# First token loads moved to GpSimd's queue, first weights in four long-row transfers

## The chip, the cores and the metric

The kernel runs on all 8 cores of one Trainium2 chip, one program with its own share of the tokens on each core. The time of a run is the device time of the slowest core in microseconds (us). Engines are called PE (TensorE), DVE (VectorE), ACT (ScalarE), POOL (GpSimd) and SP (SyncE) in rows of the profile.

## The reference, cut to what matters

```python
# x: (1, 8192, 2048), D = 2048, H = 8192
i, f, g = x @ Wi.T, x @ Wf.T, x @ Wg.T
a = exp(log_sigmoid(f))
b = silu(i) * (1.0 - a)
h = linear_scan(a, b)                       # h[s] = a[s] * h[s-1] + b[s]
xg = h * silu(g)
y = xg * rsqrt(mean(xg**2) + 1e-5) * w_norm
x = layernorm(x + y @ Wo.T)
# feed forward with ternary weights
xq = activation_quant(rms_norm(x))
p = silu(xq @ sign(W_g).T) * (xq @ sign(W_u).T)
x = layernorm(x + p @ sign(W_d).T)
```

## The kernel before, in words

Each core owns 1024 tokens and recomputes 128 tokens ahead of them (TW = 1152), so that the scan can start from zero without the other cores. Weights and tokens come in as float32 and are cast on the chip.

The first layer runs over 16 tiles of 128 output columns (the variable `e`). For one tile TensorE forms f, i and g for all tokens by 16 steps over chunks of 128 input columns (`c`); the weights of the tile are in WT, the cast tokens of chunk `c` in XB. Tile 0 is special, since its data arrive while it runs. Its loop goes chunk by chunk: for each chunk f, i and g together, 8 matmuls (L353, L355 and L357 twice, L361, L363). It waits for `s_c0` (ScalarE's weight casts, L837, one quarter of the weights for four chunks) and for `v_x` (VectorE's cast of the chunk from XS to XB, L567). The tiles after it run with all of XB in place, from weights that are staged two loads to a matrix.

All loads are issued by SyncE, in the order of its program: three small constants (L271 to L273), then four times three weight quarters (L276, 512 of 2048 columns of each matrix's tile 0, into W0) and four token chunks (L280, 128 rows of 4608 bytes, into XS). After these come the staging loads (L293): 512 KB each into the four slots of STG, in a fixed order f, g, i, wo for tile 1, then the same for the next, each waiting until its slot has been emptied by the cast of the load four places earlier. The first four (two halves of f, two of g for tile 1) wait for nothing.

When tile 0's f is done, ScalarE takes tanh into TH (L843), VectorE forms A (L582) and casts the f weights of tile 1 (L577), and with that TensorE begins tile 1. From there TensorE has work all along: fifteen more tiles, the output projection, the quantized feed-forward part in products of 8 matmuls (L481) and the down projection (L528), whose results VectorE adds up (L809).

Of the kernel before, what the change touches and what calls it, by code (L numbers as in the profile page):

```python
# [7 lines left out]
F32 = mybir.dt.float32  # L8
# [6 lines left out]
D = 2048  # L15
T = 1024
WIN = 128
TW = WIN + T
H = 8192
NC_ = D // 128  # L20
# [50 lines left out]
def ends_block(i):  # L71

    return (i + 3) % NB == 0
# [25 lines left out]
def emptied(load):  # L99

    return STAGED[:load + 1].count(STAGED[load])
# [21 lines left out]
def build_nc():  # L123
    nc = bass.Bass("TRN2", target_bir_lowering=False)

    xt = nc.dram_tensor("xt", [NC_, 128, TW], F32, kind="ExternalInput").ap()
    xn = nc.dram_tensor("xn", [T, D], F32, kind="ExternalInput").ap()
    wf = nc.dram_tensor("wf", [NC_, 128, D], F32, kind="ExternalInput").ap()
    wi = nc.dram_tensor("wi", [NC_, 128, D], F32, kind="ExternalInput").ap()
    wg = nc.dram_tensor("wg", [NC_, 128, D], F32, kind="ExternalInput").ap()  # L130
# [7 lines left out]
    out = nc.dram_tensor("out", [T, D], F32, kind="ExternalOutput").ap()  # L138

    ctx = ExitStack()  # L140
    with ctx:
        def sem(name):
            return ctx.enter_context(nc.semaphore(name))


        cin = sem("const_in")
        x_in = [sem(f"x_in{c}") for c in range(NC_)]
        w_first = [sem(f"w_first{q}") for q in range(4)]
# [18 lines left out]
        s_c0 = sem("s_c0")  # L167
# [10 lines left out]
        def at(name, shape, dtype, offset):  # L178
            return nc.alloc_sbuf_tensor_at(name, shape, dtype, offset=base + offset)
# [38 lines left out]

        r2 = r1 + 81920
        XS = at("XS", [128, NC_ * TW], F32, r2)  # L220
        W0 = [at(f"W0{j}", [128, D], F32, r2 + 73728 + 8192 * j) for j in range(3)]
        Y = at("Y", [128, NT * D], BF16, r2)
        XQ = at("XQ", [128, NT * D], F16, r2)
        r3 = r2 + 32768
# [38 lines left out]
        def x2(t):  # L263
            return X2[:, t * D:(t + 1) * D]
# [3 lines left out]


        def sync_program(sync):  # L270
            sync.dma_start(out=IDB[:], in_=idb_in[:, :]).then_inc(cin, 16)  # L271
            sync.dma_start(out=IDF[:], in_=idf_in[:, :]).then_inc(cin, 16)
            sync.dma_start(out=WN[:], in_=wn_in[:, :]).then_inc(cin, 16)  # L273
            for q in range(4):
                for j, src in enumerate((wf, wi, wg)):
                    sync.dma_start(out=W0[j][:, 512 * q:512 * q + 512],  # L276
                                   in_=src[0, :, 512 * q:512 * q + 512]
                                   ).then_inc(w_first[q], 16)
                for c in range(4 * q, 4 * q + 4):
                    sync.dma_start(out=XS[:, c * TW:(c + 1) * TW],  # L280
                                   in_=xt[c]).then_inc(x_in[c], 16)

            def stage(load, src):

                if load >= SLOTS:
                    before = STAGED[load - SLOTS]
                    if before == "x":
                        sync.wait_ge(v_x1, 2 * emptied(load - SLOTS))
                    elif before == "v":
                        sync.wait_ge(v_free, emptied(load - SLOTS))  # L290
                    else:
                        sync.wait_ge(s_free, emptied(load - SLOTS))
                sync.dma_start(out=STG[load % SLOTS][:], in_=src).then_inc(w[load % SLOTS], 16)  # L293

            def cols(h):
                return slice(HALF * h, HALF * h + HALF)

            for e in range(NC_):
                if e + 1 < NC_:
                    for h in range(2):  # L300
                        stage(L_F[e + 1, h], wf[e + 1, :, cols(h)])
                    for h in range(2):
                        stage(L_G[e + 1, h], wg[e + 1, :, cols(h)])
                    for h in range(2):
                        stage(L_I[e + 1, h], wi[e + 1, :, cols(h)])
                for h in range(2):
                    stage(L_WO[e, h], wo[e * 128:(e + 1) * 128, cols(h)])
            for t in range(NT):
                for h in range(2):
                    stage(L_X[t, h], xn[t * 128:(t + 1) * 128, cols(h)])  # L310

            def signs(i, part):
                src = fg if i % 2 == 0 else fu
                stage(L_A[i, part], src[2 * (i // 2 + 1) + part // 2, :, cols(part % 2)])

            def down(j, h):
                stage(L_WD[j, h], fd[j * 128:(j + 1) * 128, cols(h)])

            for part in (0, 2):
                for i in (-2, -1):  # L320
                    signs(i, part)
                    signs(i, part + 1)
            for j in (0, 1):
                down(j, 0)
                down(j, 1)
            for i in (0, 1):
                for part in range(4):
                    signs(i, part)
            for i in range(NW):
                if ends_block(i):  # L330
                    down(i + 2, 0)
                    down(i + 2, 1)
                if i + 2 < NW:
                    signs(i + 2, 0)
                    signs(i + 2, 1)
                if not ends_block(i):
                    down(i + 2, 0)
                if i + 2 < NW:
                    signs(i + 2, 2)
                if not ends_block(i):  # L340
                    down(i + 2, 1)
                if i + 2 < NW:
                    signs(i + 2, 3)
            for t in range(NT):
                sync.wait_ge(s_out, t + 1)
                sync.dma_start(out=out[t * 128:(t + 1) * 128, :],
                               in_=x2(t)).then_inc(stored, 16)
            sync.wait_ge(stored, 16 * NT)


        def tensor_program(tensor):
# [478 lines left out]

        def scalar_program(scalar):
            scalar.preload_act_table_set("silu_and_others")
            scalar.wait_ge(cin, 48)
            for q in range(4):
                scalar.wait_ge(w_first[q], 48)
                for j in range(3):
                    scalar.copy(WT[0][j][:, 512 * q:512 * q + 512],  # L837
                                W0[j][:, 512 * q:512 * q + 512]).then_inc(s_c0, 1)
            for e in range(NC_):
                scalar.wait_ge(pe_f, e + 1)  # L840
                if e >= 1:
# [179 lines left out]

        with nc.Block() as blk:
            blk.sync(sync_program)
            blk.tensor(tensor_program)
            blk.vector(vector_program)
            blk.scalar(scalar_program)
# [6 lines left out]
def _get_nc():  # L1033
    if "nc" not in _NC_CACHE:
        _NC_CACHE["nc"] = build_nc()
    return _NC_CACHE["nc"]
# [34 lines left out]
```

## Time and profile before

| | |
|---|---|
| time of the runs, median (lowest to highest) | 1821.65 us (1817.91 to 2073.32) |
| profiled execution | 1819.29 us |
| its span on the slowest core, 6 | 1817.7 us |
| spans of the other cores | 1810.4 to 1817.0 us |
| TensorE busy | 1731.4 us, 95% |
| VectorE busy | 1066.3 us, 59% |
| ScalarE busy | 760.0 us, 42% |
| mean DMA rate | 163 GB/s |

The span runs from the first to the last instruction of a core; the profiled execution's time lies 1.6 us above it. All rows and times below are of core 6 in that execution, counted from the start of its span.

### The profile page before, as it was taken

To read this page: it belongs to the slowest core of one execution; us is meant where nothing else is said; L and a number is where in the kernel's file an instruction comes from. 1 tells how busy PE (TensorE), PEld (TensorE's weight loads), DVE (VectorE), ACT (ScalarE), POOL (GpSimd) and SP (SyncE) were. 2 spreads that over 40 slices of the span, in tenths; PEclk is the share of its full clock that TensorE was granted. 3 is DMA by queue.
4 is the path that set the end of the run, shared out by engine and by line. 5 is a ranking of instruction groups with operands and counts; after the bars stand their busy time and mean duration, and the time that the engine had idled before them with its cause. 6 is when DMAs were issued, how large, how long until landed. Compare 5 with 4: busy or idle time off the path is not lost.

```text
span 1817.7 us, 25575 instructions; the slowest of 8 cores (1810.4 to 1817.7 us)
## 1 busy us (share of the span) xinstructions
PE 1731.4 (95%) x8368; PEld 794.5 (44%) x8368; DVE 1066.3 (59%) x1530; ACT 760.0 (42%) x905; POOL 0.2 (0%) x4
## 2 busy tenths in 40 slices
PE   3899999999988999999999999999999999999984
PEld 1344444444443444444444444444444444444431
DVE  1443344335765757667566675656757566575767
ACT  1343333331326363533636336263352634526333
POOL 0000000000000000000000000000000000000000
PEclk8899999999998999999999999999999999999998
DMA  8665655541226463744627356373563745537423
GB/s 230 214 207 185 186 187 185 188 159 47 70 84 218 139 209 107 241 127 152 207 90 250 124 165 199 94 244 121 178 185 100 234 131 186 174 105 232 128 95 148
DMA packets 80912, 296.42 MB, mean 163 GB/s; under 512 B 9232, under 2 KB 9360, under 8 KB 79760
## 3 DMA queue, kind: packets, MB, share of 16 engines
q1 hardware_dynamic: 80784, 294.79, 50.8%
q8 instruction: 71, 1.16, 0.3%
q14 instruction: 57, 0.47, 0.1%
HBM read 286.37 MB, written 8.39 MB: 162 GB/s over the span
## 4 chain that ended last, share of the span: by engine, by line
PE 84%; DVE 6%; issue 4%; DMA 2%; SPq 2%; ACT 1%; DVEq 0%; ACTq 0%
PE PS L481 41%; PE PS L528 23%; PE PS L355 6%; PE PS L357 6%; PE PS L361 3%; PE PS L363 3%; PE PS L353 2%; DVE X L642 1%; DVE X L809 1%; DMA XS<-xt 1%; DMA STG<-fu 1%; SPq L280 1%; DVE AM L658 1%; SPq L276 1%; PE PS L400 1%
## 5 line engine op out<-in xcount | busy, mean ns | idle before, releaser
L528 PE MATMUL PS<-WD,P 128*128 128x512 bf16 x2048 | 451.6, 381 | 22.0 <-DVE X L809 19.5
L809 DVE SCALAR_TENSOR_TENSOR X<-PS,RS,X 128x512 f32<-128x512 f32 x512 | 373.1, 748 | 41.7 <-PE PS L528 8.9
L528 PEld LDWEIGHTS PS<-WD,P 128*128 128x128 bf16 x2048 | 198.0, 98 | 275.6 <-issue 56.9
L878 ACT ACTIVATE A<-STG 128x1024 f16<-128x1024 f32 x256 | 265.9, 1051 | 81.2 <-DMA STG<-fu 50.9
L481 PE MATMUL PS<-XQ,A 128*128 128x512 f16 x992 | 234.8, 379 | 0.0
L481 PE MATMUL PS<-XQ,S 128*128 128x512 f16 x992 | 234.3, 379 | 0.0
L481 PE MATMUL PS<-BT,A 128*128 128x512 f16 x992 | 234.2, 379 | 0.0
L952 ACT COPY PS<-PS 128x512 f32<-128x512 f32 x62 | 35.4, 570 | 412.4 <-PE PS L481 411.6
L355 PE MATMUL PS<-XB,WT 128*128 128x512 bf16 x512 | 198.5, 388 | 0.0
L357 PE MATMUL PS<-XB,WT 128*128 128x512 bf16 x512 | 198.2, 387 | 0.0
L481 PEld LDWEIGHTS PS<-XQ,A 128*128 128x128 f16 x992 | 97.2, 98 | 117.7 <-issue 1.1
L481 PEld LDWEIGHTS PS<-XQ,S 128*128 128x128 f16 x992 | 97.1, 98 | 117.0
L481 PEld LDWEIGHTS PS<-BT,A 128*128 128x128 f16 x992 | 97.1, 98 | 117.0
L353 PE MATMUL PS<-XB,WT 128*128 128x128 bf16 x512 | 113.6, 222 | 35.0 <-DVE XB L567 32.4
L878 ACT ACTIVATE WD<-STG 128x1024 bf16<-128x1024 f32 x128 | 134.7, 1056 | 5.4 <-DMA STG<-fd 5.1
L481 PE MATMUL PS<-BT,S 128*128 128x512 f16 x496 | 118.5, 382 | 2.6 <-ACT PS L945 2.6
L400 PE MATMUL PS<-WO,Y 128*128 128x512 bf16 x512 | 113.4, 383 | 0.0
L930 ACT ACTIVATE GT<-TG 128x512 f16<-128x512 f32 x124 | 77.1, 627 | 57.6 <-DVE TG L762 32.6
L361 PE MATMUL PS<-XB,WT 128*128 128x512 bf16 x256 | 98.5, 385 | 0.0
L363 PE MATMUL PS<-XB,WT 128*128 128x512 bf16 x256 | 98.0, 383 | 0.0
L353 PEld LDWEIGHTS PS<-XB,WT 128*128 128x128 bf16 x512 | 50.8, 99 | 99.5 <-issue 41.7
L355 PEld LDWEIGHTS PS<-XB,WT 128*128 128x128 bf16 x512 | 50.8, 99 | 61.8 <-issue 3.6
(89 smaller groups left out, 1278.3 us busy)
## 6 DMA issues: line engine op xcount, KB each, us to landing
STG<-fg SPq DMA_DIRECT2D x128, 512.0 KB, 5.6
STG<-fu SPq DMA_DIRECT2D x128, 512.0 KB, 5.6
STG<-fd SPq DMA_DIRECT2D x128, 512.0 KB, 5.8
STG<-wo SPq DMA_DIRECT2D x32, 512.0 KB, 7.9
STG<-wf SPq DMA_DIRECT2D x30, 512.0 KB, 6.6
STG<-wg SPq DMA_DIRECT2D x30, 512.0 KB, 8.3
STG<-wi SPq DMA_DIRECT2D x30, 512.0 KB, 6.3
XS<-xt SPq DMA_DIRECT2D x16, 576.0 KB, 20.4
```

The costliest lines, as they stand in the source:

```text
L353: tensor.matmul(ps[:, 0:WIN], lhsT, xb(c, 0, WIN), start=(c == 0), stop=(c == NC_ - 1))
L355: tensor.matmul(ps[:, WIN:WIN + 512], lhsT, xb(c, WIN, 512), start=(c == 0), stop=(c == NC_ - 1))
L357: return tensor.matmul(ps[:, WIN + 512:TW], lhsT, xb(c, WIN + 512, 512), start=(c == 0), stop=(c == NC_ - 1))
L361: tensor.matmul(PG[:, 0:512], lhsT, xb(c, WIN, 512), start=(c == 0), stop=(c == NC_ - 1))
L363: return tensor.matmul(PG[:, 512:1024], lhsT, xb(c, WIN + 512, 512), start=(c == 0), stop=(c == NC_ - 1))
L400: return tensor.matmul(bank(n % 5), y_tiles[:, t, c, :], WO[:, c * D + 512 * o:c * D + 512 * o + 512], start=(c == 0), stop=(c == NC_ - 1))
L481: mm = tensor.matmul(bank(into), tile(weights, c), moving[:, :, c, :], start=(first and c == 0), stop=(c == 7), skip_group_check=True)
L528: return tensor.matmul(bank(5 + m % 3), P[:, k * T + 128 * t:k * T + 128 * t + 128], WD[:, k * D + 512 * o:k * D + 512 * o + 512], start=( ...
L809: vector.scalar_tensor_tensor(x2_part(t, o), bank(5 + m % 3), RS[:, t:t + 1], x2_part(t, o), ALU.mult, ALU.add).then_inc(v_acc, 1)
L878: scalar.activation(dst, STG[load % SLOTS][:], AF.Sign).then_inc(s_free, 1)
L930: scalar.activation(dst[:], src[:], AF.Silu).then_inc(s_silu, 1)
L952: scalar.copy(bank(4), bank(2 + i % 2)).then_inc(s_z, 1)
```

## The change

The 16 token chunks are issued by GpSimd, which had no program of its own before. The first tile's weights are laid out anew in memory (`w0`), so that one quarter of all three matrices is one transfer of 128 rows of 6144 bytes in place of three transfers with rows of 2048 bytes. SyncE issues these four first, then the constants, then waits for chunk 11 (`x_in[NC_ - 5]`), then goes on to the staging loads. ScalarE waits for one transfer a quarter instead of three, and for the constants after its casts instead of ahead of them.

```diff
-        W0 = [at(f"W0{j}", [128, D], F32, r2 + 73728 + 8192 * j) for j in range(3)]
+        W0 = [at(f"W0{q}", [128, 1536], F32, r2 + 73728 + 6144 * q) for q in range(4)]
...
         def sync_program(sync):
+
+            for q in range(4):
+                sync.dma_start(out=W0[q][:], in_=w0[q]).then_inc(w_first[q], 16)
             sync.dma_start(out=IDB[:], in_=idb_in[:, :]).then_inc(cin, 16)
             sync.dma_start(out=IDF[:], in_=idf_in[:, :]).then_inc(cin, 16)
             sync.dma_start(out=WN[:], in_=wn_in[:, :]).then_inc(cin, 16)
-            for q in range(4):
-                for j, src in enumerate((wf, wi, wg)):
-                    sync.dma_start(out=W0[j][:, 512 * q:512 * q + 512],
-                                   in_=src[0, :, 512 * q:512 * q + 512]
-                                   ).then_inc(w_first[q], 16)
-                for c in range(4 * q, 4 * q + 4):
-                    sync.dma_start(out=XS[:, c * TW:(c + 1) * TW],
-                                   in_=xt[c]).then_inc(x_in[c], 16)
+
+            sync.wait_ge(x_in[NC_ - 5], 16)
...
+        def gpsimd_program(gpsimd):
+            for c in range(NC_):
+                gpsimd.dma_start(out=XS[:, c * TW:(c + 1) * TW], in_=xt[c]).then_inc(x_in[c], 16)
...
             scalar.preload_act_table_set("silu_and_others")
-            scalar.wait_ge(cin, 48)
             for q in range(4):
-                scalar.wait_ge(w_first[q], 48)
+                scalar.wait_ge(w_first[q], 16)
                 for j in range(3):
                     scalar.copy(WT[0][j][:, 512 * q:512 * q + 512],
-                                W0[j][:, 512 * q:512 * q + 512]).then_inc(s_c0, 1)
+                                W0[q][:, 512 * j:512 * j + 512]).then_inc(s_c0, 1)
+            scalar.wait_ge(cin, 48)
...
             blk.sync(sync_program)
+            blk.gpsimd(gpsimd_program)
```

## Rows read from the trace of the kernel before

**Rows 1.** Page, whole span: span, busy times, TensorE's busy tenths in 40 slices.

```profile
span 1817.7 us, 25575 instructions; the slowest of 8 cores (1810.4 to 1817.7 us)
...
PE 1731.4 (95%) x8368; PEld 794.5 (44%) x8368; DVE 1066.3 (59%) x1530; ACT 760.0 (42%) x905; POOL 0.2 (0%) x4
...
PE   3899999999988999999999999999999999999984
```

**Rows 2.** Waits of TensorE, 60 to 1818 us: total, times, longest.

```profile
PE PS L528 <- DVE X L809: 19.5, 22, 2.2
```

**Rows 3.** Waits of all engines, 0 to 66 us.

```profile
DVE XB L567 <- DMA XS<-xt: 47.5, 16, 14.7
ACT WT L837 <- DMA W<-wg: 47.2, 4, 12.6
...
PE PS L353 <- DVE XB L567: 32.4, 4, 16.9
```

**Rows 4.** Tile XS, core 6: issues (ns) and landings, minimum, median, maximum.

```profile
L280 SPq DMA_DIRECT2D XS<-xt x16: 432/1708/3220, 3.9 to 38.9; - x16
...
DMA to landing us min/median/max: 12.0/20.4/24.5
```

**Rows 5.** Timeline, 0 to 67 us: start and duration in us, engine, line.

```profile
1.06 0.38 SPq L271 DMA_DIRECT2D IDB<-idb  x1
...
2.44 0.43 SPq L276 DMA_DIRECT2D W<-wf  x1
...
3.86 6.50 SPq L280 DMA_DIRECT2D XS<-xt  x4
...
42.20 1.98 SPq L293 DMA_DIRECT2D STG<-wf  x2
...
60.18 0.76 DVE L567 CAST XB<-XS 128x1152 bf16<-128x1152 f32 x1 [0.66 <-DMA XS<-xt]
...
63.12 1.13 ACT L843 ACTIVATE TH<-PS 128x1152 f32<-128x1152 f32 x1 [6.93 <-PE PS L357]
...
65.03 1.29 DVE L577 CAST WT<-STG 128x1024 bf16<-128x1024 f32 x2
...
66.58 0.26 PE L353 MATMUL PS<-XB,WT 128*128 128x128 bf16 x1 [2.63 <-DVE WT L577]
```

**Rows 6.** Busy time, granted clock, DMA share and GB/s of four stretches.

```profile
core 6: us, PE busy (x) PEld busy (x) DVE busy (x) ACT busy (x) POOL busy (x), PEclk, DMA share, GB/s
36.00:40.00 4.00, 2.84 (x17) 1.17 (x14) 0.00 (x0) 0.00 (x0) 0.00 (x0) 1.00 0.86 191
44.00:48.00 4.00, 3.14 (x10) 1.37 (x11) 1.47 (x2) 0.00 (x0) 0.00 (x0) 0.50 0.96 305
52.00:56.00 4.00, 0.80 (x4) 0.19 (x2) 0.03 (x1) 1.47 (x3) 0.00 (x0) 1.00 0.62 238
60.00:64.00 4.00, 3.95 (x22) 1.74 (x20) 0.76 (x1) 0.88 (x1) 0.00 (x0) 1.00 0.43 176
```

**Rows 7.** DMA view of 4 to 8, 12 to 16, 56 to 60, 2 to 60 us.

```profile
DMA packets 318, 0.45 MB, mean 113 GB/s; under 512 B 81, under 2 KB 105, under 8 KB 318
...
q1 hardware_dynamic: 318, 0.45, 76.0%
...
DMA packets 308, 1.16 MB, mean 290 GB/s; under 512 B 35, under 2 KB 35, under 8 KB 308
...
q1 hardware_dynamic: 308, 1.16, 96.5%
...
DMA packets 216, 0.86 MB, mean 215 GB/s; under 512 B 24, under 2 KB 24, under 8 KB 215
...
q1 hardware_dynamic: 215, 0.84, 51.4%
...
DMA packets 4831, 14.06 MB, mean 242 GB/s; under 512 B 789, under 2 KB 917, under 8 KB 4830
...
q1 hardware_dynamic: 4830, 14.04, 85.3%
```

More of the change, by code:

```diff
@@ L127, in build_nc @@
     xn = nc.dram_tensor("xn", [T, D], F32, kind="ExternalInput").ap()
+    w0 = nc.dram_tensor("w0", [4, 128, 1536], F32, kind="ExternalInput").ap()
     wf = nc.dram_tensor("wf", [NC_, 128, D], F32, kind="ExternalInput").ap()
@@ L1059 @@
         idf=np.eye(128, dtype=np.float32))
+    shared["w0"] = np.ascontiguousarray(
+        np.stack([shared[n][0].reshape(128, 4, 512) for n in ("wf", "wi", "wg")], axis=2)
+        .transpose(1, 0, 2, 3).reshape(4, 128, 1536))
     in_maps = []
```

## Prediction, made before the changed kernel was seen

> **What bounds the kernel now.** I read the page's table and slices first [rows 1]. TensorE is busy for 1731.4 us of the 1817.7 us span, its slices stand at eight or nine tenths from the second on, and only the first (3) and the last (4) fall far short. A change to the first loads can therefore pay only in the first slices, about 66 us, and what it saves there reaches the end one for one, since TensorE has nearly no waiting left behind it: after 60 us its largest waits are the 19.5 us on VectorE's accumulations, and these do not depend on when the kernel got going [rows 2].
>
> Next the waits of the first 66 us [rows 3]. Read them as a chain: TensorE waited 32.4 us in four pieces for VectorE's cast of a token chunk (L567), and that cast waited 47.5 us, before each of its 16 runs, for the chunk's transfer. ScalarE's weight casts waited 47.2 us for weights, in four pieces too. Nobody computes late; the start is a wait for transfers.
>
> Then what sets the transfers. From issue to landing a chunk of 576 KB takes 20.4 us [rows 4], while SyncE needs 0.43 to 3.22 us to issue one, so they lie in a queue before the DMA engines, and SyncE is held back by that queue (an issue that finds it short takes 0.43 us, the first four chunks take 6.50 us [rows 5]). The start moves 12.6 MB (16 chunks of 0.590 MB, 12 weight quarters of 0.262 MB) and ends with the last chunk: its cast starts at 60.18 us, tanh of the first tile at 63.12, and the second tile's first matmul at 66.58 [rows 5].
>
> Last how well the 16 DMA engines are used [rows 6, 7]. From 12 to 16 us they are 96.5% busy at 290 GB/s. From 4 to 8 us, when the packets are weight rows of 2 KB, they are 76% busy and move 113 GB/s; from 36 to 40 us, a second weight phase, 86% and 191 GB/s. From 52 to 64 us the share is 62, 51 and 43%, though the last token chunks have not all landed. I read that as about half of the engines having finished while the rest still work off their own queue.
>
> **The change, part by part.** All is summed against the profiled execution: 1819.29 us, with a span of 1817.7 us. The median of the runs shown is 1821.65 us, 2.4 us more, and within what executions of one kernel differ by.
>
> 1. Longer weight rows. The data packets of a stretch are those of its count that are not under 2 KB. From 4 to 8 us: 16 engines x 4 us x 76.0% = 48.6 engine-us over 213 packets of 2 KB, 228 ns each. From 12 to 16 us, nearly all token rows of 4.6 KB: 61.8 over 273, 226 ns each. From 56 to 60 us, token and staging rows of about 4.4 KB with half of the engines at rest: 32.9 over 192, 171 ns each [rows 7]. A packet costs about the same whether it carries 2 KB or 4.6 KB; so short rows are dear. Over 2 to 60 us there are 0.853 x 58 x 16 = 792 engine-us. The token chunks (2048 packets) take 350 to 463 of them (at 171 or 226 ns), the 330 staging packets 57 at 171 ns; that leaves 272 to 385 for the 1536 weight packets, or 17 to 24 us of all 16 engines. Afterwards the same bytes are 512 packets of 6 KB: at the token rows' 49 ns per KB (226 ns by 4.6 KB) 301 ns each, 9.6 us; at the undisturbed 39 ns per KB 240 ns, 7.7 us. The saving is 7.4 to 16 us if a packet's time goes by such a rule, and nothing, or below nothing, if eight cores reading at once are held at the rate of today. I take 8 us, near the low end: by the sum below 12.6 MB and 2.1 MB of staging then move in 52 us, 283 GB/s as a mean, and the full stretches of today give 290 and 305 [rows 6, 7].
>
> 2. An earlier start. Three constants go ahead of the first weights now, and the first weight issue is at 2.44 us instead of the 1.06 us at which SyncE begins [rows 5]. The gain is 1.4 us. GpSimd has nothing else to do (0.2 us of work [rows 1]), so its first chunk isn't later than now (3.86 us) unless its issue is slow. The constants land behind the weights; ScalarE waits for them only after its 12 casts, VectorE and TensorE use them after the projections. No cost.
>
> 3. The token loads on GpSimd's queue. No row shows GpSimd issuing a transfer, so its price is bounded from both sides: as quick as SyncE's 0.43 us [rows 5], in which case nothing is lost and nothing gained, as SyncE's issues already run 20 us ahead of the landings; and at most what moves the end of the stage, which would need 16 issues to take over 50 us, 3.1 us each (SyncE's longest, held up by its queue, is 3.22 us [rows 4]). I take no cost. Weights and tokens now go side by side from two queues rather than in groups of four chunks. The first chunk and the first weight quarter are both there when 1.4 MB have moved, as now, so TensorE starts at about 16 us again. From then on weights run ahead of need, and the chunks come evenly instead of in four bursts. TensorE needs 2.5 us a chunk at 1.2 GHz (0.31 us for each of 8 matmuls, 44 to 48 us, granted 0.50) and 1.44 us at full clock (60 to 64 us, granted 1.00) [rows 6]; chunks arrive every 1.8 to 2 us, so it falls a little behind at the low clock, becomes continuous by that, and catches up when the clock rises. What it needs in all, 23 to 40 us from 16 us on, fits before the last chunk.
>
> The Trainium skill, DMA: Bandwidth & Descriptors, "Issuing engines are not separate DMA queues", speaks against this part: transfers issued on several engines run on the same 16 DMA engines, and only sequencer time is saved. The 20.4 us from issue to landing agree with it [rows 4], and by it the queue split alone is worth 0 us, as in my sum; a reader who hoped for twice the rate from two queues would have put the stage's end 20 us earlier.
>
> 4. The new wait and the staging loads. SyncE waits for chunk 11 before it issues the first four staging loads (512 KB each, second tile's f and g weights). Queued behind it on SyncE is nothing else; those who wait for the loads are casts like VectorE's at 65.03 us, over 20 us after the issue [rows 5], so some lateness costs nothing. Their place does matter. Today they are issued from 42.20 us on [rows 5], behind every chunk in the one queue, and delay no chunk. Afterwards they lie in another queue than the last four chunks and can be served beside them. Their 512 packets at 171 ns are 5.5 us of 16 engines; between 0 (the chunks first) and 5.5 us (all staging ahead of the last chunk) I take 4, because the two sets have equal packet counts and alternate once both are queued. The same page, "Queues, rings and completion order", has each engine go round its queues packet by packet; by it this term would be nearly the full 5.5 us, and no row of this kernel, with its data on one queue, shows it.
>
> 5. The tail. The last four chunks are cast 1.4 us apart now (0.76 us of cast and 0.66 idle ahead of the last) and TensorE is a chunk behind: tanh starts 2.94 us after the last cast starts [rows 5]. With chunks coming evenly it needs the cast (0.76 us) and three matmuls at either clock, about 2 us. Gain 0.9 us. From tanh to the second tile's first matmul the 3.46 us stay.
>
> Sum: -8 - 1.4 + 4 - 0.9 = -6.3 us. The last cast moves from 60.2 to about 55 us, the second tile from 66.6 to about 60.3. Span 1811.4, time 1813 us.
>
> **The rivals.**
> A, slower. The rate of the engines that finish last does not improve with longer rows, because they wait for memory and not per packet, and the staging loads now go ahead of the last chunks on just these engines. Their price today: 6.3 MB, half of 12.6, in 56 us, 112 GB/s. With 1.05 MB of staging more they need 65.5 us; less 1.4 and 0.9, the second tile starts 7 us later: 1826 us. It decides as soon as part 1 saves under 3 us. For it: packets of equal time point to waiting, and waiting goes where the bytes are. Against it: the 76% share at 113 GB/s.
> B, a wash. Part 1 brings 3 us or so and the staging loads take them back: 1817 to 1821 us.
> C, GpSimd's issue is the bound. At 5 us an issue the last chunk is issued at 76 us and lands near 80, 20 us later: 1839 us. Only above 3.1 us each does it decide.
> D, the full saving of part 1 (16 us) and no delay by staging: 1804 us or a little less.
>
> **How the numbers follow.** Forecast (-3 to -11 us) 0.48; B 0.22; A 0.15; D 0.10; C 0.05. The range runs from D's 1804 to between B and A, 1825 us: outside lie half of A, C and a little of D. For the forecast alone it is 1808 to 1817 us. A measurement of this kernel can tell about 2%, 36 us, from no change. The whole start is 66 us, of which 16 chunks at full clock need 23, so faster by over 2% is next to impossible (0.01), slower needs GpSimd at 6 us an issue (0.02), the rest is within 2%.
>
> **What the changed profile would show.** Part 1: fewer packets (1024 less on the weight side), a higher GB/s from 4 to 16 us, the 16 casts of L567 in an even row rather than four groups. Part 3: GpSimd's issues well under 3 us; TensorE with many short waits in place of four long ones. Part 4: staging issued near 40 us, and the gap between the last four chunks longer than that between the ones before. Part 5: tanh about 2 us behind the last cast. I am wrong if the last cast starts after 58 us, if GpSimd issues a chunk only when an earlier one has landed, or if TensorE's clock stays at the low level through the stage, so that it is still several chunks behind at the end.

## The result, and the profile after

| | before | changed |
|---|---|---|
| median of five runs | 1821.74 us | 1807.88 us |
| ratio to before, 95% interval | | 0.992 [0.9897, 0.9943] |
| profiled execution, its span on the slowest core | 1819.29, 1817.7 us (core 6) | 1807.88, 1806.3 us (core 1) |
| spans of the cores, mean | 1814.1 us | 1801.0 us |
| first token cast, mean over cores | 15.4 us | 13.4 us |
| last token cast, mean | 59.2 us | 48.3 us |
| tanh of tile 0, mean | 62.8 us | 50.0 us |

The ratios leave out executions in which the cores of one die (cores 0 to 3 or 4 to 7) had a clearly lower granted clock and a longer span than the others, of which one kernel below, e6, had too many for a ratio; the medians are over all runs. The change makes the kernel 13.9 us faster by the medians. The spans of the cores are 13.1 us shorter in the mean and tanh is 12.8 us earlier: the start brought all of it, and from tanh to the end a core needs 1751.0 us in the mean, against 1751.3 before.

The page of the changed kernel, against [rows 1]: TensorE is busy 5.6 us less, its first slice holds 4 tenths instead of 3.

```profile
span 1806.3 us, 25568 instructions; the slowest of 8 cores (1795.9 to 1806.3 us)
...
PE 1725.8 (96%) x8368; PEld 791.0 (44%) x8368; DVE 1066.5 (59%) x1530; ACT 760.3 (42%) x905; POOL 8.7 (0%) x20
...
PE   4899999999988999999999999999999999999984
```

The waits of its first 66 us, against [rows 3] (us in total, times, longest us):

```profile
DVE XB L570 <- DMA XS<-xt: 37.1, 16, 12.1
...
PE PS L356 <- DVE XB L570: 25.9, 12, 14.4
ACT WT L839 <- DMA W<-w: 13.5, 4, 5.6
```

The cast of the chunks waits 10 us less, TensorE 6.5 us less and in twelve pieces instead of four, ScalarE's weight casts 34 us less, since all weights now come early. Issues and landings of the token chunks, against [rows 4]:

```profile
L351 POOL DMA_DIRECT2D XS<-xt x16: 527/527/662, 1.6 to 9.5; - x16
...
DMA to landing us min/median/max: 11.8/26.8/40.2
```

GpSimd issues a chunk in 0.53 us and is done with all 16 at 10 us. Chunks land a median of 26.8 us behind their issue, so the queue in front of the DMA engines is as long as ever. The timeline, against [rows 5]:

```profile
1.07 2.82 SPq L274 DMA_DIRECT2D W<-w  x4
...
7.93 1.66 ACT L839 CAST WT<-W 128x512 bf16<-128x512 f32 x3 [5.58 <-DMA W<-w]
...
13.47 0.76 DVE L570 CAST XB<-XS 128x1152 bf16<-128x1152 f32 x1 [12.13 <-DMA XS<-xt]
...
38.83 1.03 SPq L291 DMA_DIRECT2D STG<-wf  x2
...
43.39 0.76 DVE L570 CAST XB<-XS 128x1152 bf16<-128x1152 f32 x1 [1.77 <-DMA XS<-xt]
45.17 0.76 DVE L570 CAST XB<-XS 128x1152 bf16<-128x1152 f32 x1 [1.02 <-DMA XS<-xt]
49.82 0.76 DVE L570 CAST XB<-XS 128x1152 bf16<-128x1152 f32 x1 [3.89 <-DMA XS<-xt]
...
51.47 1.13 ACT L846 ACTIVATE TH<-PS 128x1152 f32<-128x1152 f32 x1 [29.01 <-PE PS L360]
...
54.93 0.27 PE L356 MATMUL PS<-XB,WT 128*128 128x128 bf16 x1 [2.32 <-DVE WT L580]
```

The last but one chunk is cast at 45.17 us, the last one 4.65 us later, where 1.8 us was the pace before them: here the staging loads issued from 38.83 us on are served beside the chunks. Tanh starts 1.65 us behind the last cast. Stretches of the stage, columns as in [rows 6]:

```profile
4.00:8.00 4.00, 0.00 (x0) 0.00 (x0) 0.00 (x0) 0.07 (x1) 4.00 (x9) 1.00 0.96 261
12.00:16.00 4.00, 1.62 (x6) 0.79 (x7) 0.76 (x1) 0.99 (x2) 0.00 (x0) 1.00 0.99 301
16.00:20.00 4.00, 2.04 (x9) 0.58 (x7) 0.76 (x1) 1.66 (x3) 0.00 (x0) 1.00 0.96 321
36.00:40.00 4.00, 3.59 (x20) 1.44 (x19) 1.79 (x3) 0.00 (x0) 0.00 (x0) 1.00 1.02 334
48.00:52.00 4.00, 1.27 (x8) 0.63 (x8) 0.76 (x1) 0.53 (x1) 0.00 (x0) 0.98 0.55 218
```

The DMA engines are 96 to 102% busy from 4 us on and move 261 to 334 GB/s; no half-busy stretch is left ahead of the last chunk (in the kernel before it took up 52 to 60 us [rows 6, 7]). The DMA view of 4 to 8 us, against the first of [rows 7]:

```profile
DMA packets 190, 1.04 MB, mean 261 GB/s; under 512 B 16, under 2 KB 16, under 8 KB 190
...
q1 hardware_dynamic: 173, 0.96, 84.7%
q0 software_dynamic: 17, 0.08, 11.4%
```

That is 61.5 engine-us (96.1% of 64) for 174 data packets, nearly all rows of 6 KB, and 1.04 MB: 59 us of one engine per MB, where it was 108 with the rows of before.

### The profile page after: what moved, and what is told of

Its sections match the earlier page's. It is cut to its first block, busy times and chain, and to the rows that moved or that the text cites. A ratio compares the mean times of both kernels' runs of the same rounds, so it can differ in the third digit from the quotient of the medians.

```text
span 1806.3 us, 25568 instructions; the slowest of 8 cores (1795.9 to 1806.3 us)
## 1 busy us (share of the span) xinstructions
PE 1725.8 (96%) x8368; PEld 791.0 (44%) x8368; DVE 1066.5 (59%) x1530; ACT 760.3 (42%) x905; POOL 8.7 (0%) x20
## 3 DMA queue, kind: packets, MB, share of 16 engines
q0 software_dynamic: 2304, 9.44, 1.6%
## 4 chain that ended last, share of the span: by engine, by line
PE 85%; DVE 6%; issue 4%; DMA 4%; ACT 1%; POOL 0%; DVEq 0%; ACTq 0%; POOLq 0%; SPq 0%
PE PS L484 41%; PE PS L531 23%; PE PS L358 6%; PE PS L360 6%; PE PS L366 3%; PE PS L364 3%; DMA XS<-xt 2%; PE PS L356 2%; DVE X L645 1%; DVE X L812 1%; DMA STG<-fu 1%; DVE AM L661 1%; PE PS L403 1%; DVE T L669 1%; PE PS L468 0%
## 5 line engine op out<-in xcount | busy, mean ns | idle before, releaser
L881 ACT ACTIVATE A<-STG 128x1024 f16<-128x1024 f32 x256 | 266.0, 1051 | 46.1 <-DMA STG<-fu 25.3
L484 PE MATMUL PS<-XQ,A 128*128 128x512 f16 x992 | 235.2, 380 | 0.0
L484 PE MATMUL PS<-XQ,S 128*128 128x512 f16 x992 | 234.3, 379 | 0.1
L484 PE MATMUL PS<-BT,A 128*128 128x512 f16 x992 | 234.2, 379 | 0.0
L358 PE MATMUL PS<-XB,WT 128*128 128x512 bf16 x512 | 195.5, 382 | 0.0
L360 PE MATMUL PS<-XB,WT 128*128 128x512 bf16 x512 | 195.5, 382 | 0.0
L484 PEld LDWEIGHTS PS<-XQ,A 128*128 128x128 f16 x992 | 97.3, 98 | 118.0 <-issue 1.7
L484 PEld LDWEIGHTS PS<-XQ,S 128*128 128x128 f16 x992 | 97.0, 98 | 117.4 <-issue 0.6
L484 PEld LDWEIGHTS PS<-BT,A 128*128 128x128 f16 x992 | 97.1, 98 | 117.0
L484 PE MATMUL PS<-BT,S 128*128 128x512 f16 x496 | 118.1, 381 | 4.0 <-ACT PS L948 4.0
L366 PE MATMUL PS<-XB,WT 128*128 128x512 bf16 x256 | 97.5, 381 | 0.0
L364 PE MATMUL PS<-XB,WT 128*128 128x512 bf16 x256 | 97.4, 380 | 0.0
L356 PEld LDWEIGHTS PS<-XB,WT 128*128 128x128 bf16 x512 | 50.3, 98 | 95.5 <-issue 37.7
L403 PEld LDWEIGHTS PS<-WO,Y 128*128 128x128 bf16 x512 | 50.4, 99 | 60.2 <-issue 2.4
## 6 DMA issues: line engine op xcount, KB each, us to landing
XS<-xt POOLq DMA_DIRECT2D x16, 576.0 KB, 26.8
```

The source lines that it names most:

```text
L356: tensor.matmul(ps[:, 0:WIN], lhsT, xb(c, 0, WIN), start=(c == 0), stop=(c == NC_ - 1))
L358: tensor.matmul(ps[:, WIN:WIN + 512], lhsT, xb(c, WIN, 512), start=(c == 0), stop=(c == NC_ - 1))
L360: return tensor.matmul(ps[:, WIN + 512:TW], lhsT, xb(c, WIN + 512, 512), start=(c == 0), stop=(c == NC_ - 1))
L364: tensor.matmul(PG[:, 0:512], lhsT, xb(c, WIN, 512), start=(c == 0), stop=(c == NC_ - 1))
L366: return tensor.matmul(PG[:, 512:1024], lhsT, xb(c, WIN + 512, 512), start=(c == 0), stop=(c == NC_ - 1))
L403: return tensor.matmul(bank(n % 5), y_tiles[:, t, c, :], WO[:, c * D + 512 * o:c * D + 512 * o + 512], start=(c == 0), stop=(c == NC_ - 1))
```

## The experiments

Each is compared on its chip with the kernel before. "First cast", "last cast" and "tanh" are read from the timelines of all eight cores of the profiled execution, in us, as means; they leave out what happens after the start, and between two executions of one kernel (changed and e1, e4 and e12) they differ by 0.5 us at most. By the data packets of a stretch those of 2 KB and more are meant.

| kernel | first cast | last cast | tanh | span, mean | ratio to before, interval |
|---|---|---|---|---|---|
| before | 15.4 | 59.2 | 62.8 | 1814.1 | 1 |
| changed | 13.4 | 48.3 | 50.0 | 1801.0 | 0.992 [0.9897, 0.9943] |
| e1 changed, again | 13.1 | 47.8 | 49.6 | 1800.2 | 0.9903 [0.9865, 0.9941] |
| e2 long rows, one queue, order of before | 10.9 | 46.0 | 48.1 | 1800.6 | 0.9912 [0.9888, 0.9936] |
| e3 short rows, two queues | 13.1 | 58.0 | 59.7 | 1812.7 | 0.9976 [0.9957, 0.9995] |
| e4 long rows, one queue, weights first | 16.7 | 44.2 | 45.9 | 1798.2 | 0.9888 [0.9842, 0.9934] |
| e5 short rows lying together | 10.8 | 46.5 | 48.2 | 1802.7 | 0.9927 [0.9911, 0.9942] |
| e6 changed, token rows halved | 13.5 | 48.2 | 50.0 | 1801.1 | none |
| e7 changed, staging after chunk 15 | 13.3 | 44.9 | 46.6 | 1800.5 | 0.9932 [0.9911, 0.9954] |
| e8 e4 with two chunks a transfer | 18.2 | 44.5 | 46.8 | 1799.2 | 0.9918 [0.99, 0.9936] |
| e9 short rows every 6144 bytes | 10.9 | 46.1 | 48.0 | 1802.2 | 0.9926 [0.9912, 0.994] |
| e10 short rows every 8448 bytes | 11.8 | 47.9 | 50.0 | 1803.6 | 0.9938 [0.9924, 0.9952] |
| e11 long rows every 8192 bytes | 11.5 | 47.2 | 49.6 | 1799.7 | 0.9914 [0.9896, 0.9933] |
| e12 e4 again | 16.8 | 44.0 | 45.7 | 1799.1 | 0.9911 [0.9888, 0.9933] |

The theory at first was the prediction's (R): long rows save the time, the second queue is worth nothing; against it, that the second queue keeps the engines even (Q). e1 is the yardstick.

> The changed kernel once more, as the yardstick for the other kernels run beside it on the same chip. Every theory expects the last token cast at 47 to 50 us (before: 58 to 60), the tanh of the first tile at 48.5 to 51.5 us, and 10 to 15 us less than the kernel before.

Measured: last cast 47.8, tanh 49.6 us, 0.9903. As expected.

**e2, long rows alone.**

```diff
 # against the kernel before, SyncE's program
-                for j, src in enumerate((wf, wi, wg)):
-                    sync.dma_start(out=W0[j][:, 512 * q:512 * q + 512],
-                                   in_=src[0, :, 512 * q:512 * q + 512]
-                                   ).then_inc(w_first[q], 16)
+                sync.dma_start(out=W0[q][:], in_=w0[q]).then_inc(w_first[q], 16)
```

> One queue and the order of before (constants, then four times a weight quarter and four chunks, all from SyncE), but the weights as four transfers with rows of 6144 bytes. Theory R (long rows save the time, as the prediction had it, 8 us and more; the queue is worth nothing): last cast at 50 to 52 us, 8 to 10 us faster than before. Rival Q (the second queue keeps all 16 DMA engines evenly busy, the rows matter little): last cast at 57 to 60 us, 0 to 3 us faster, and a DMA share of about one half in the last 8 us before the last chunk, as in the kernel before.

Measured: last cast 46.0 us, tanh 14.7 us earlier than before, more than the whole change brings (12.8 to 13.2). No second queue is needed. R expected the last cast at 50 to 52 us; it came 4 to 6 us earlier than that. Two more things differ from the kernel before here and in every kernel below with its order. The weights come out of `w0`, which counts for e10; and ScalarE waits for the constants after its casts, which can't count, since in the kernel before the constants have landed by 5.0 us and the first weight quarter by 13.9.

**e3, the queues alone.**

```diff
 # against the changed kernel
-                sync.dma_start(out=W0[q][:], in_=w0[q]).then_inc(w_first[q], 16)
+                for j, src in enumerate((wf, wi, wg)):
+                    sync.dma_start(out=W0[q][:, 512 * j:512 * j + 512],
+                                   in_=src[0, :, 512 * q:512 * q + 512]
+                                   ).then_inc(w_first[q], 16)
```

> Tokens from GpSimd's queue, all weights first from SyncE's, the wait for chunk 11 kept, but the weights in twelve transfers with rows of 2048 bytes as before. Theory R: the 1536 short packets cost what they cost before, so the last cast is at 57 to 60 us, 0 to 3 us faster than before. Rival Q: last cast at 50 to 52 us, 8 to 10 us faster.

Measured: last cast 58.0, tanh 59.7 us, 3.1 us earlier than before; Q is refuted. Two stretches of its slowest core, 7 to 15 us ahead of its last cast at 58.6 us:

```profile
44.00:48.00 4.00, 3.30 (x11) 1.23 (x12) 1.18 (x2) 0.52 (x1) 0.00 (x0) 0.57 0.57 206
48.00:52.00 4.00, 3.82 (x22) 1.60 (x20) 1.96 (x3) 1.14 (x3) 0.00 (x0) 1.00 0.52 207
```

The engines are 57 and 52% busy while chunks are missing: the half-busy end that stood in the kernel before from 52 to 60 us is here too. It comes with the weight transfers of before, not with the queue.

That it is a part of the engines that lags can be read from the landing signals, of which the trace has 16 for each chunk; I take one to come from each engine. On core 6 of the kernel before, chunk 0 has eight signals at 10.9 to 12.0 us and eight at 15.2 to 15.9. The distance between the two eights, as means, is 4 us for the chunks behind the first weight quarter, 6 behind the second, 10 to 11 behind the third and 11 to 12 behind the fourth, and chunk 15 has eight signals at 46.5 to 49.7 us and eight at 56.2 to 60.1. Core 0 shows the same halves; on core 3 only the last four signals of chunk 15 are late, 54.0 to 58.2 us against 49.8 for the twelfth. In e3 chunk 15 has eight at 44.4 to 45.9 and eight at 51.8 to 58.5 us (core 3).

**e4, one queue, weights first.**

```diff
 # against the changed kernel; gpsimd_program is gone
             for q in range(4):
                 sync.dma_start(out=W0[q][:], in_=w0[q]).then_inc(w_first[q], 16)
+            for c in range(NC_):
+                sync.dma_start(out=XS[:, c * TW:(c + 1) * TW],
+                               in_=xt[c]).then_inc(x_in[c], 16)
...
-            sync.wait_ge(x_in[NC_ - 5], 16)
```

> The changed kernel's order and rows, with everything on SyncE's queue: four long-row weight transfers, the constants behind them... the 16 chunks right after the weights, then the constants, then staging, without the wait for chunk 11. Theory R: as fast as the changed kernel or up to 4 us faster, because staging stands behind the last chunk in the one queue (last cast at 45 to 49 us). Rival Q: last cast at 56 to 59 us, 1 to 4 us faster than before. In both the first chunk is cast later than in the changed kernel, at 16 to 18 us, as all weights stand ahead of it.

Measured: last cast 44.2 us, tanh 45.9 us, 4 us ahead of the changed kernel. The first cast is 3.3 us later, which costs nothing. The second tile begins at 49.7 us in the mean, against 53.5 and 53.1 in the changed kernel and e1. This is the best of the kernels by the start. What it is worth in time is taken up with e12.

Up to here rows and their place in memory had been changed together. e5 parts them: P says that a packet has its price, L that the place is dear.

**e5, short rows that lie together.**

```diff
 # against e2; the host lays w0 out as [4, 3, 128, 512]
-                sync.dma_start(out=W0[q][:], in_=w0[q]).then_inc(w_first[q], 16)
+                for j in range(3):
+                    sync.dma_start(out=W0[q][:, 512 * j:512 * j + 512],
+                                   in_=w0[q, j]).then_inc(w_first[q], 16)
```

> Order and queue of before, weights again in twelve transfers with rows of 2048 bytes, but the 128 rows of a transfer lie one behind the other in memory instead of every 8192 bytes. Theory P (a packet has its own price, so the row length counts): the mean over the cores of the first tanh at 60 to 63 us, as before (62.8). Rival L (what was dear is where the rows lie, 2 KB out of every 8 KB of memory, the length counts little): 48 to 51 us, as with long rows (48.1).

Measured: tanh at 48.2 us, with long rows 48.1. P, the step of the prediction, is refuted: for the start, rows of 2048 bytes in twelve transfers are as good as rows of 6144 in four. The DMA view of its 4 to 8 us:

```profile
DMA packets 508, 0.96 MB, mean 240 GB/s; under 512 B 85, under 2 KB 99, under 8 KB 508
...
q1 hardware_dynamic: 508, 0.96, 104.0%
```

409 data packets against 213 in the same 4 us of the kernel before [rows 7]: 163 ns for a packet instead of 228, although some token rows are among them (2.3 KB in the mean). And the engines end together (the 16 signals of chunk 15 come from 43.0 to 46.8 us); its slowest core casts its last chunk at 46.9 us and its DMA engines are full until then:

```profile
40.00:44.00 4.00, 2.84 (x10) 1.19 (x11) 1.68 (x3) 0.08 (x1) 0.00 (x0) 0.70 1.04 301
44.00:48.00 4.00, 3.40 (x17) 1.50 (x16) 1.36 (x2) 0.00 (x0) 0.00 (x0) 0.87 0.95 301
```

Behind the last chunk only staging is left. Its loads take rows of 4096 bytes every 8192 out of `wf` and `wg`, the same tensors from which the kernel before takes its short rows, and they run at 350 GB/s:

```profile
48.00:50.00 2.00, 1.39 (x8) 0.45 (x5) 0.19 (x1) 1.13 (x1) 0.00 (x0) 1.00 0.92 350
```

**e6, more packets on the token side.**

```diff
 # against the changed kernel
-                gpsimd.dma_start(out=XS[:, c * TW:(c + 1) * TW], in_=xt[c]).then_inc(x_in[c], 16)
+                for k in range(2):
+                    gpsimd.dma_start(out=XS[:, c * TW + 576 * k:c * TW + 576 * k + 576],
+                                     in_=xt[c, :, 576 * k:576 * k + 576]).then_inc(x_in[c], 16)
```

> The changed kernel with every token chunk cut into two transfers with rows of 2304 bytes, taken out of rows of 4608 in memory: 2048 packets more. Theory P with the prediction's price (a packet costs about 200 ns whatever it carries): 2048 x 200 ns over 16 engines is 26 us more, mean first tanh at 70 to 76 us and a loss of 20 us and more against the changed kernel (mean tanh 49.6 to 50.0). Rival L: the two halves of a row are read one soon after the other from the same stretch of memory, 0 to 5 us more. In between, 5 to 15 us, the price of a short packet would be a wait that depends on the layout and on the load.

Measured: tanh 50.0 us, nothing lost. As a test of a packet's price it failed, though, as the token queue in the DMA views of 2 to 50 us shows, the changed kernel's first, e6's second:

```profile
q0 software_dynamic: 2304, 9.44, 60.4%
...
q0 software_dynamic: 2560, 9.44, 59.9%
```

The same 9.44 MB come in 2304 and 2560 packets; 256 more fit 16 more transfers that each end with one packet an engine. The data packets then stayed at 2048, of 4.6 KB, so the half rows, if they were moved by themselves, don't show as packets. What was doubled for certain is the number of transfers, and that is free: GpSimd is busy for 18.0 us rather than 8.7. The shortest of its executions took 1805.1 us.

**e7, staging held until the last chunk.**

```diff
 # against the changed kernel
-            sync.wait_ge(x_in[NC_ - 5], 16)
+            sync.wait_ge(x_in[NC_ - 1], 16)
```

> The changed kernel with the staging loads held until chunk 15 has landed instead of chunk 11. Theory S (staging served beside the last four chunks holds them up by 4 us, as the prediction had it): mean last cast 4 us earlier (48 to 44 us), but the second tile's first matmul no earlier or up to 3 us later than in the changed kernel (52 to 55 us), as its f weights now land 6 to 8 us behind the last chunk. Rival: staging costs the chunks nothing, the last cast stays at 47 to 50 us and the second tile starts 4 to 6 us later.

Measured: last cast 44.9 us, 2.9 to 3.4 us earlier, so staging beside the tokens holds them up by some 3 us (S). On its slowest core VectorE then waits for the f weights instead:

```profile
44.95 0.76 DVE L570 CAST XB<-XS 128x1152 bf16<-128x1152 f32 x1 [0.63 <-DMA XS<-xt]
47.91 0.76 DVE L585 TENSOR_SCALAR A<-TH 128x1152 f32<-128x1152 f32 x1 [2.20 <-ACT TH L846]
50.95 0.69 DVE L580 CAST WT<-STG 128x1024 bf16<-128x1024 f32 x1 [2.28 <-DMA STG<-wf]
52.32 0.69 DVE L580 CAST WT<-STG 128x1024 bf16<-128x1024 f32 x1 [0.68 <-DMA STG<-wf]
```

A is done at 48.67 us, and the two halves of the f weights, issued only at 44.93, are cast at 50.95 and 52.32. The second tile begins at 52.5 us in the mean, against 53.1 and 53.5 of the two executions of the changed kernel: what the tokens gained, staging gives back nearly whole.

**e8, longer rows still.**

```diff
 # against e4; the host lays xt out as [8, 128, 2304]
-            for c in range(NC_):
-                sync.dma_start(out=XS[:, c * TW:(c + 1) * TW],
+            for c in range(NC_ // 2):
+                sync.dma_start(out=XS[:, 2 * c * TW:(2 * c + 2) * TW],
                                in_=xt[c]).then_inc(x_in[c], 16)
```

> The one-queue kernel (weights, then tokens, then staging from SyncE) with two token chunks in one transfer with rows of 9216 bytes: 1024 packets fewer. Theory P: 1024 packets at 50 to 200 ns less over 16 engines, the mean first tanh 3 to 8 us earlier than in the one-queue kernel (45.9 us), except that the casts come in pairs. Rival M (long rows are held by what the memory gives eight cores at once, about 320 to 350 GB/s a core): 0 to 1 us earlier, perhaps 1 us later because a pair lands later than its first chunk.

Measured: tanh 46.8 us against 45.9 and 45.7, 1 us later (M). This time the trace has the longer packets, 1025 of 8 KB and more, and they change nothing in the rate: 308 GB/s from 2 to 50 us, against 307 in e4 (slowest cores). This is the second refutation of P.

e5 leaves open what is dear about a row's place: gaps between rows as such (N), or that all rows start at the same place of an 8192-byte period (A). Three kernels with the order and queue of before part them.

**e9, short rows every 6144 bytes.**

```diff
 # against e2, from the layout of the changed kernel
+                for j in range(3):
+                    sync.dma_start(out=W0[q][:, 512 * j:512 * j + 512],
+                                   in_=w0[q, :, 512 * j:512 * j + 512]
+                                   ).then_inc(w_first[q], 16)
```

> Order and queue of before, twelve transfers with rows of 2048 bytes, taken out of the changed kernel's layout, so that the rows of one transfer start every 6144 bytes. Theory A (alignment: rows that all start at the same place of an 8192-byte period lie on a part of the memory only): mean first tanh at 47 to 50 us, as with contiguous rows (48.2). Rival N (rows with gaps between them are dear at any pitch): 58 to 63 us, as before (62.8).

Measured: tanh 48.0 us. Gaps of 4096 bytes between rows cost nothing. Its 4 to 8 us, 402 data packets, 152 ns each (2.2 KB in the mean):

```profile
DMA packets 537, 0.90 MB, mean 226 GB/s; under 512 B 107, under 2 KB 135, under 8 KB 537
...
q1 hardware_dynamic: 537, 0.90, 95.4%
```

**e10, short rows every 8448 bytes.**

```diff
 # against e2; w0 holds the three matrices, [3, 128, 2112], 64 columns of padding
+                    sync.dma_start(out=W0[q][:, 512 * j:512 * j + 512],
+                                   in_=w0[j, :, 512 * q:512 * q + 512]
+                                   ).then_inc(w_first[q], 16)
```

> As the kernel before in order, queue, row length (2048 bytes) and gaps, with one size changed: each row of the weights is padded by 256 bytes, so that rows start every 8448 bytes and not every 8192. Theory A: mean first tanh at 47 to 51 us. Rival N: 60 to 63 us, as before. If it lies in between, the pad is too small to spread the rows.

Measured: tanh 50.0 us. The transfers have the number, order and row length of the kernel before; the distance of the rows is 256 bytes more, and that brings 12.8 of the 14.7 us. This is the clearest of the runs, and it bears A out. One other thing differs: the rows come out of the new tensor `w0` and no longer out of `wf`, `wi` and `wg`. An unpadded `w0` with these short rows was not run, so the tensors' own place in memory is not excluded by this run; against it stand the staging loads of e5, 350 GB/s out of `wf` and `wg`. Nor is it known that the period is 8192 bytes: shorter powers of two as the distance were not tried, except rows lying together (e5). Its 4 to 8 us, 376 data packets, 156 ns each:

```profile
DMA packets 435, 0.86 MB, mean 215 GB/s; under 512 B 59, under 2 KB 59, under 8 KB 435
...
q1 hardware_dynamic: 435, 0.86, 91.7%
```

**e11, long rows every 8192 bytes.**

```diff
 # against e2; w0 is [4, 128, 2048], the last 512 columns unused
-                sync.dma_start(out=W0[q][:], in_=w0[q]).then_inc(w_first[q], 16)
+                sync.dma_start(out=W0[q][:], in_=w0[q, :, 0:1536]).then_inc(w_first[q], 16)
```

> Long rows of 6144 bytes as in the one-queue kernel with the order of before, but starting every 8192 bytes. Theory A: the rows cover three quarters of each period, mean first tanh at 48 to 51 us against 48.1 without gaps. Rival N: above 54 us.

Measured: tanh 49.6 us, 1.5 us later than without gaps. Long rows are a remedy too, even at the distance of 8192 bytes. That this is because they cover three quarters of each period is argued, not shown.

**e12, e4 once more.**

> The one-queue kernel again in more rounds, to see whether its tanh, 4 us earlier than in the changed kernel, shows in the time. If what is saved at the start reaches the end whole: ratio to before about 0.9885 against 0.991 to 0.992 of the changed kernel, a mean span over the cores of 1797 to 1799 us. If it is given back later: a ratio of 0.991 and a mean span of 1800 us and more.

Measured: 0.9911, a mean span of 1799.1 us, tanh 45.7. The ratios don't decide, since their intervals overlap. The medians are 1804.19 (e4) and 1803.03 us, against 1807.88 and 1806.17 (e1). What decides is the mean of the eight cores' spans, which the record has for every execution and not for the profiled one alone. Over the executions that the ratios use it is 1799.4 to 1801.9 us in the seven of the changed kernel and e1, 1800.7 in the mean, and 1796.5 to 1799.1 us in eight of the nine of e4 and e12, 1800.7 in the ninth, 1797.9 in the mean. The kernel before has 1814.4 to 1815.3 us on the three chips used. So the better start is worth 2.8 us at the end, with a standard error of 0.6. The way there, in the profiled executions, as means over the cores: tanh 4.0 us earlier, the second tile 3.6, the first matmul of the output projection 2.9 (389.3 and 388.9 us against 392.1 and 391.9). The one-queue kernel is the better one.

What hides this in the time of a run is how a single core fares long after the start. Cores 0 and 1 of the changed kernel in its profiled execution, spans 1795.9 and 1806.3 us, in the stretch from 560 to 620 us:

```profile
560.00:620.00 60.00, 59.58 (x276) 26.73 (x275) 42.17 (x60) 23.13 (x30) 0.00 (x0) 1.00 0.49 154
...
560.00:620.00 60.00, 55.91 (x250) 24.55 (x249) 39.49 (x54) 26.20 (x32) 0.00 (x0) 0.97 0.57 183
```

Core 0 runs 276 matmuls there and core 1 250, 26 x 0.22 = 5.6 us less of work done. The third product of 8 matmuls (L484) tells them apart, core 0's first, then core 1's with what came ahead of it and behind:

```profile
564.66 1.89 PE L484 MATMUL PS<-BT,S 128*128 128x512 f16 x8 [0.40 <-ACT PS L948]
...
570.32 1.06 ACT L881 ACTIVATE A<-STG 128x1024 f16<-128x1024 f32 x1 [2.72 <-DMA STG<-fu]
...
572.53 0.58 ACT L948 COPY PS<-PS 128x512 f32<-128x512 f32 x1
...
573.26 2.80 PE L484 MATMUL PS<-BT,S 128*128 128x512 f16 x8 [3.97 <-ACT PS L948]
...
574.00:576.00 2.00, 2.00 (x7) 0.74 (x6) 0.91 (x2) 0.00 (x0) 0.00 (x0) 0.52 0.91 184
```

On core 0 TensorE waits 0.40 us for ScalarE's copy (L948). On core 1 ScalarE has first waited 2.72 us for the transfer of feed-forward weights that it casts ahead of the copy, and TensorE waits 3.97 us. Only behind that pause does the granted clock fall, to 0.52 from 574 to 576 us, and the product takes 2.80 us and not 1.89. Which core is the slowest changes from execution to execution (core 1 here, core 5 in e1's), and the time is that of the slowest of eight. Why the transfer comes late on some cores was not tried.

One difference stays open. e5 and e9, with short rows, are level with e2 at tanh and at the output projection (390.8 and 390.4 us against 390.6), but the down projection begins at 595.8 and 595.2 us against 593.7, and the mean spans over all their executions are 1802.4 and 1801.5 us against 1799.9. Some 2 us are lost between these two points, and no run shows why.

## Why the prediction was right, and where not

The time, 1807.88 us, lies in the stated range, 5 us under the 1813 forecast and at the very edge of the forecast's own band, 1808 to 1817: the sum had 6.3 us of gain at the second tile, and at tanh it was 12.8. What bounds the start was read rightly: the wait of the casts for transfers, the full passing-on to the end, no cost of ScalarE's, VectorE's and the constants' part. The largest term had a wrong reason, though, and it was sized too small; that the range held in spite of it is owed to the wide bound of part 1, and is in part luck.

1. Longer rows. The step that failed is "a packet costs about the same whether it carries 2 KB or 4.6 KB; so short rows are dear". A 2 KB packet took 228 ns in the one place where the trace showed nearly only such packets, and I took its size for the cause. e5 and e9 have the same packets at 163 and 152 ns and lose nothing at tanh, and e10 restores most of it by a pad of 256 bytes. Dear was that the 128 rows of a transfer, 2048 bytes each, start every 8192 bytes. The Trainium skill, DMA: Bandwidth & Descriptors, "Latency and other measured facts", tells of such a loss in copies between HBM tensors at row pitches of 512 KiB and more, cured there by 4 KiB of padding and not by 192 bytes, its mechanism an inference; here a pitch of 8 KiB does it with rows of 2 KB, and 256 bytes are enough (tanh 62.8 against 50.0 us). That the memory's parts are what the rows collide on is argued, not shown. The size was off too: 8 us forecast, 13.2 us measured at the last cast and 14.7 at tanh (e2), since I priced the packets as a mean over all engines, and the lag of half of the engines, which stands alone from 52 us on and grows from the first weight quarter, was a consequence of the same rows: in e5 and e2 it is gone, in e3 it is there. I had read the lag from [rows 6, 7] and then left it out of part 1's sum. The bound from above, 16 us, held it.

2. The earlier start, 1.4 us, was not tried by itself. e2 has the constants ahead of the weights as before and is no later than the changed kernel.

3. The token loads on GpSimd. No cost of issue, as said: 0.53 us each, far from 3.1. The queues and the order together brought 3.1 us with the old rows (e3), but against the same rows in one queue they cost 1.5 to 1.9 us (e1 and the changed kernel against e2), and 3.7 to 4.3 us against e4 and e12. Wrong was how TensorE would fare: it was to fall behind at the low clock and catch up. The first chunk and the first weights didn't arrive together (casts at 13.47 and 7.93 us on the slowest core), and TensorE, which waited for a cast eleven more times, was never far behind. The last matmul of 512 columns of the first chunk, and the first matmuls of the second, on the slowest core:

```profile
16.68 0.63 PE L366 MATMUL PS<-XB,WT 128*128 128x512 bf16 x1
...
19.27 0.22 PE L356 MATMUL PS<-XB,WT 128*128 128x128 bf16 x1 [1.96 <-DVE XB L570]
...
19.32 0.38 PE L358 MATMUL PS<-XB,WT 128*128 128x512 bf16 x1
```

0.63 us against 0.38, so only the first chunk went at half speed (the granted clock is shown as 1.00 there already). From 19 us on the full 2.4 GHz stayed, granted 1.00 in the stretches shown above up to 40 us, with waits of up to 1.96 us between chunks, where I had it catching up out of the low clock. In the kernel before, the stretch at the low clock in [rows 6] follows a wait of 6.02 us:

```profile
44.86 0.27 PE L353 MATMUL PS<-XB,WT 128*128 128x128 bf16 x1 [6.02 <-DVE XB L567]
```

4. The new wait and staging: 4 us forecast, 2.9 to 3.4 measured (e7), well under the 5.5 us of the upper bound. It shows as one gap of 4.65 us ahead of the last chunk, not as longer gaps between the last four. The remedy has a limit: with staging held back longer the second tile waits for it.

5. The tail: 0.9 us forecast. Tanh stood 3.6 us behind the last cast in the mean and now stands 1.7 behind, a gain of 1.9 us. On the core from which I had read it was 2.94 us, and other cores were worse.

Sum at tanh: -14.7 (rows, e2, its shorter tail of 1.5 us within it) + 1.7 (queues and staging, e2 to the changed kernel) = -13.0, against the measured -12.8 and -13.2.

Rival A (no gain from the rows, 7 us slower) needed a rate of the lagging engines that stays; it rose. Rival C (GpSimd's issue) would have needed 3.1 us an issue. Rival D, the full saving of part 1, came near the size of the rows' gain (16 us against 14.7 at tanh), and staging's 3 us stood between it and the result.

## What to carry to other kernels

A transfer that takes a narrow column block out of a matrix whose row is a power of two long (here 2 KB out of every 8 KB) should be laid out anew or its rows padded before queues are thought about: at tanh, padding each row by 256 bytes was worth as much as the whole change. Blocks of 4 KB out of every 8 KB, as in staging, ran at 350 GB/s here; other widths and distances were not run. When packets of one kind look slow in a trace, their size and their place are confounded; change one of them alone before you explain. And put loads that are needed later behind the urgent ones in one queue: in a second queue they were served beside them and held up the last chunk by 3 us. To see a gain of a few us, compare the mean span of all cores over all executions; the slowest core of each hides it.

## What the runs showed of the hardware that was not expected

- Rows of 2048 bytes at a distance of 8192 bytes: tanh at 62.8 us; at 8448, 50.0; at 6144, 48.0; contiguous, 48.2. Rows of 6144 bytes at 8192: 49.6, contiguous: 48.1. The first of these, and it alone, reads the tensors `wf`, `wi` and `wg`, the others read `w0`.
- With rows of 2048 bytes at 8192 the DMA share falls to about one half while loads are missing, with one queue or two (62 and 51% busy before, 57 and 52% in e3); eight of the 16 landing signals of the last chunk then come 10 to 11 us behind the other eight, as means (before, cores 0 and 6; e3, core 3). With the other layouts the share stays at 95% and more (e5 at 44 to 48 us).
- On GpSimd's queue two transfers of 2304-byte rows were recorded with as many data packets as one with 4608-byte rows.
- TensorE kept the full clock, granted 1.00, through waits of up to 1.96 us between chunks (busy 2.04 of the 4 us from 16 us on); in the kernel before it was granted 0.50, 1.2 GHz, after a pause of 6.02 us before the stretch at 44 to 48 us [rows 6].
